# Norm sums inside the finishing loops, 39 routed steps with a shared half chunk, and rows turned one sub-step sooner

## The diff under test

- The bn_stats of the norms n1, n3, n5 and n7, and those of h (m1n), run inside the loop of the stage before, for the two tiles (or the one tile) that a step has just finished; aggregation and power (`rstd_of_rows`, `rms_of_rows`) follow at that stage's end. The addition of h to x moves into the loop of the self attention, two tiles at a time. Five norm stages and `add_h` go as stages.
- m1 has 39 steps in place of 40. Its sixth chunk holds the 64 remaining gate columns and the 64 remaining up columns side by side: one group of 6 matmuls in place of two; the down products of that chunk read 64 partitions.
- In all three gated feed-forwards the rows are turned at sub-step -4 in place of -3; in the routed ones the gather is issued at sub-step max(-10, -2 nh) in place of -7 (nh chunks: -10 for m1, -8 for m5) and the index copied at max(-11, -2 nh) in place of -8.

```diff
-PICK_STEPS = TOKENS * PICKED // STEP_ROWS + EXPERTS
+PICK_STEPS = TOKENS * PICKED // STEP_ROWS + EXPERTS - 1
 ...
-    for b in (n - 2, n - 1, n):
+    for b in range(n // 2 * 2 - 2, n + 1):
 ...
+def rstd_of_rows(nc, c, pool, pow_done, second=None):
+
+    def col(i):
+        return c.consts[:, i:i + 1].broadcast_to([P, TILES])
+    var = c.mv[:, :, 1]
+    out = c.rstd1 if second is not None else c.rstd
+    nc.gpsimd.tensor_tensor(c.tmp_a[:], var, col(0), ALU.add).then_inc(pow_done, 1)
+    pool.wait_ge(pow_done, 1)
+    nc.gpsimd.tensor_tensor(out[:], c.tmp_a[:], col(1), ALU.pow).then_inc(pow_done, 1)
+    if second is not None:
+
+        pool.wait_ge(pow_done, 2)
+        nc.gpsimd.tensor_tensor(c.tmp_a[:], out[:], out[:], ALU.mult).then_inc(pow_done, 1)
+        pool.wait_ge(pow_done, 3)
+        nc.gpsimd.tensor_tensor(c.tmp_a[:], c.tmp_a[:], var, ALU.mult).then_inc(pow_done, 1)
+        pool.wait_ge(pow_done, 4)
+        nc.gpsimd.tensor_tensor(c.tmp_a[:], c.tmp_a[:], col(second), ALU.add).then_inc(pow_done, 1)
+        pool.wait_ge(pow_done, 5)
+        nc.gpsimd.tensor_tensor(c.tmp_a[:], c.tmp_a[:], col(1), ALU.pow).then_inc(pow_done, 1)
+        pool.wait_ge(pow_done, 6)
+        nc.gpsimd.tensor_tensor(c.rstd[:], c.tmp_a[:], out[:], ALU.mult).then_inc(pow_done, 1)
+
+
+def rms_of_rows(nc, c, pool, pow_done):
+
+    def col(i):
+        return c.consts[:, i:i + 1].broadcast_to([P, TILES])
+    mean, var = c.mv[:, :, 0], c.mv[:, :, 1]
+    nc.gpsimd.tensor_tensor(c.tmp_a[:], mean, mean, ALU.mult).then_inc(pow_done, 1)
+    pool.wait_ge(pow_done, 1)
+    nc.gpsimd.tensor_tensor(c.tmp_a[:], c.tmp_a[:], var, ALU.add).then_inc(pow_done, 1)
+    pool.wait_ge(pow_done, 2)
+    nc.gpsimd.tensor_tensor(c.tmp_a[:], c.tmp_a[:], col(2), ALU.add).then_inc(pow_done, 1)
+    pool.wait_ge(pow_done, 3)
+    nc.gpsimd.tensor_tensor(c.rstd[:], c.tmp_a[:], col(1), ALU.pow).then_inc(pow_done, 1)
+
+
 ...
+            if a.norm_next is not None:
+                pool.wait_ge(var_done, TILES)
+            if a.norm_next == "layer":
+                rstd_of_rows(nc, c, pool, pow_done, a.second)
+            elif a.norm_next == "rms":
+                rms_of_rows(nc, c, pool, pow_done)
 ...
+            def next_norm(b, s):
+                if a.norm_next is None:
+                    return
+                for what, _, at, steps in a.jobs:
+                    if what[:4] != "proj" or at + steps != s:
+                        continue
+                    first, n = (b.count(2, 0), 2) if what == "proj" else (b.count(2, int(what[4])), 1)
+                    dve.wait_ge(done[what], b.count(1, 1))
+                    if a.norm_next == "rms":
+                        x_rows, h_rows = (x[:, bass.ds(first, n), :] for x in (c.x, c.h))
+                        nc.vector.scalar_tensor_tensor(out=x_rows, in0=h_rows, scalar=c.gates[:, a.add_gate:a.add_gate + 1],
+                                                       in1=x_rows, op0=ALU.mult, op1=ALU.add).then_inc(added, 1)
+                    of = c.h if a.norm_next == "rms" else c.x
+                    for t in range(n):
+                        tile = b.count(2, t) if n == 2 else first
+                        nc.vector.bn_stats(c.stats[:, tile, :], of[:, tile, :]).then_inc(stat_done, 1)
+
 ...
-                over_steps(dve, nu, (early, maxima, late, normed_rows, divide, probs_lo))
+                over_steps(dve, nu, (early, maxima, late, normed_rows, divide, probs_lo, next_norm))
             else:
-                over_steps(dve, nu, (maxima, early, late, divide, normed_rows, probs_lo, clip_bounds))
+                over_steps(dve, nu, (maxima, early, late, divide, normed_rows, probs_lo, next_norm, clip_bounds))
+            if a.norm_next is not None:
+                dve.wait_ge(stat_done, TILES)
+                for t in range(TILES):
+                    nc.vector.bn_aggr(c.mv[:, t, :], c.stats[:, t, :]).then_inc(var_done, 1)
 ...
+        hid = (nh - 1 if f.half else nh) * P
+        row = 2 * hid + (P if f.half else 0)
+        up_off, gate_off, both_off, down_off = 0, hid, 2 * hid, DC * row
+
+        def lanes(j):
+
+            return slice(P // 2, P) if f.half and j == nh - 1 else slice(0, P)
+
+        def gate_at(j):
+
+            return (slice(0, P // 2), slice(0, SEQ)) if f.half and j == nh - 1 else (slice(0, P), slice(SEQ, 2 * SEQ))
 ...
             def gather(b, s):
-                if s != -7:
+                if s != max(-10, -2 * nh):
 ...
-                steps = (0, 1, n_steps - 2, n_steps - 1)
+                steps = (0, 1, n_steps - 3, n_steps - 2)
 ...
-                for i, off in enumerate((gate_off, up_off)):
+                for i, off in enumerate((both_off - s * P,) if f.half and s == nh - 1 else (gate_off, up_off)):
                     for d in range(DC):
                         last = three_products(nc, c.bank[ring(b, s)][:, i * SEQ:(i + 1) * SEQ],
-                                              weight(b, d * 2 * hid + off + s * P, P),
+                                              weight(b, d * row + off + s * P, P),
                                               [x[:, d, :] for x in xt[b.off % 2]], d == 0, d == DC - 1)
 ...
-                                          [x[:, j, t * P:(t + 1) * P] for x in g[b.off % 2]],
-                                          weight(b, down_off + j * DIM, DIM), j == 0, j == nh - 1)
+                                          [x[lanes(j), j, t * P:(t + 1) * P] for x in g[b.off % 2]],
+                                          [x[lanes(j)] for x in weight(b, down_off + j * DIM, DIM)], j == 0, j == nh - 1)
 ...
             def turn(b, s):
-                if s != -3:
+                if s != -4:
 ...
-                nc.scalar.activation(silu[ring(b, s)][:], c.bank[ring(b, s)][:, 0:SEQ], ACT.Silu,
+                nc.scalar.activation(silu[ring(b, s)][lanes(s)], c.bank[ring(b, s)][gate_at(s)[0], 0:SEQ], ACT.Silu,
 ...
-                nc.vector.scalar_tensor_tensor(out=prod[ring(b, s)][:], in0=c.bank[ring(b, s)][:, SEQ:2 * SEQ],
-                                               scalar=1.0 / W_SCALE, in1=silu[ring(b, s)][:],
+                nc.vector.scalar_tensor_tensor(out=prod[ring(b, s)][lanes(s)], in0=c.bank[ring(b, s)][lanes(s), gate_at(s)[1]],
+                                               scalar=1.0 / W_SCALE, in1=silu[ring(b, s)][lanes(s)],
 ...
             def rows(b, s):
-                if s != -4 or routed:
+                if s != -5 or routed:
 ...
             def index(b, s):
-                if s != -8 or not routed:
+                if s != max(-11, -2 * nh) or not routed:
 ...
             def rows_lo(b, s):
-                if s != -3:
+                if s != -4:
 ...
+            def next_norm(b, s):
+                if s != nh + 3 or routed:
+                    return
+                dve.wait_ge(bank_free, b.count(1, 2))
+                for t in range(2):
+                    nc.vector.bn_stats(c.stats[:, b.count(2, t), :], c.x[:, b.count(2, t), :]).then_inc(stat_done, 1)
+
             dve.sem_inc(bank_free, 1)
-            over_steps(dve, nh, (update, products, lo, rows_lo, rows, index), n_steps)
+            over_steps(dve, nh, (update, products, lo, rows_lo, rows, index, next_norm), n_steps)
             if routed:
                 stats_of_loads(nc, c, dve, reloaded, stat_done)
+            else:
+                dve.wait_ge(stat_done, TILES)
+                for t in range(TILES):
+                    nc.vector.bn_aggr(c.mv[:, t, :], c.stats[:, t, :]).then_inc(var_done, 1)
 ...
-        e0 = ExpertWeights(nc, ctx, "l0e", dram["w_l0e"], 6)
+        e0 = ExpertWeights(nc, ctx, "l0e", dram["w_l0e"], 6, half=True)
 ...
-                attention(nc, c, Attention("a0", "cross16", w["l0x"], gate=0, add_mask=dram["mask_t"], biased=True), w["l0s"], e0)
+                attention(nc, c, Attention("a0", "cross16", w["l0x"], gate=0, add_mask=dram["mask_t"], biased=True,
+                                            norm_next="layer", second=2), w["l0s"], e0)
             if stage == 1:
-                norm_stats(nc, c, "n1", second=2)
-                a1 = Attention("a1", "self16", w["l0s"], affine=True, store="h+")
+                a1 = Attention("a1", "self16", w["l0s"], affine=True, store="h+", norm_next="rms", add_gate=4)
                 a1.norm_g, a1.norm_b = dram["l0_g1"], dram["zeros"]
 ...
-                    norm_rows_of_h(nc, c, "m1n")
-                    add_h(nc, c, "m1a", 4)
 ...
-                attention(nc, c, Attention("a2", "cross64", w["l1x"], gate=1, biased=True), None, e2)
+                attention(nc, c, Attention("a2", "cross64", w["l1x"], gate=1, biased=True, norm_next="layer"), None, e2)
             if stage == 3:
-                norm_stats(nc, c, "n3")
 ...
-                attention(nc, c, Attention("a4", "cross16", w["l2x"], gate=2, clip_mask=dram["mask_rows"], biased=True), None)
```

(50 more changed lines are left out.)

## What the kernel has to compute

```python
x = x + jnp.tanh(g_xattn[0]) * _L0_xattn_ref(_layernorm(x), ctx_1024, ctx_1024, mask, ...)
x = x + jnp.tanh(g_ffn[0]) * _L0_ffn_ref(_layernorm(x), ...)      # self attention, then 8 experts, top 2
x = x + jnp.tanh(g_xattn[1]) * _L1_xattn_ref(_layernorm(x), ctx_1024, ...)
x = x + jnp.tanh(g_ffn[1]) * _L1_ffn_ref(_layernorm(x), ...)      # int8 linear
x = x + jnp.tanh(g_xattn[2]) * _L2_xattn_ref(_layernorm(x), ctx_1024, ...)   # clipped scores
x = x + jnp.tanh(g_ffn[2]) * _L2_ffn_ref(_layernorm(x), ...)      # 8 experts choose 512 rows each
x = x + jnp.tanh(g_xattn[3]) * _L3_xattn_ref(_layernorm(x), ctx_1024, ...)   # attention + gated feed-forward
x = x + jnp.tanh(g_ffn[3]) * _L3_ffn_ref(_layernorm(x), ...)      # scaled linear

# first routed feed-forward, HIDDEN = 704 = 5.5 x 128
h = x + _attention(_rmsnorm(x, g1), wq, wk, wv, wo)
y = h + _moe(_rmsnorm(h, g2), w_router, wg, wu, wd)
eo = einsum('txh,xhd->txd', silu(xf @ wg[x]) * (xf @ wu[x]), wd)
```

## The kernel as it stood

| | |
|---|---|
| time, median of 3 | 4082.85 us (4076.45 to 4086.74) |
| the profiled execution's own time | 4082.77 us, its span 4081.0 us |
| TensorE (PE) busy | 3119.8 us, 76% |
| VectorE (DVE) busy | 2677.4 us, 66% |
| ScalarE (ACT) busy | 1882.9 us, 46% |
| GpSimd (POOL) busy | 1146.1 us, 28% |

### One profiled run, no edit

How to read it: one execution, slowest core, us unless ns; L and a number is a source line. 1 busy time by engine, 2 the same in 40 slices (tenths; PEclk the granted TensorE clock), 3 DMA queues, 4 the chain that set the end, 5 groups by cost and what they waited for, 6 DMA issues and landing times. The chain is left out here.

```text
span 4081.0 us, 97777 instructions
## 1 busy us (share of the span) xinstructions
PE 3119.8 (76%) x35196; PEld 2533.6 (62%) x35196; DVE 2677.4 (66%) x6240; ACT 1882.9 (46%) x5146; POOL 1146.1 (28%) x1081
## 2 busy tenths in 40 slices
PE   4887699992399999399994289952286399998993
PEld 3665577771278888388883167741165377777882
DVE  4777578776755555477776878868743577674556
ACT  3776577771133433255662067741022256663330
POOL 6882433323144444583002000012043500000000
PEclk9998799995599999699997599975598699998998
DMA  3441000002177776341000000011065100000001
GB/s 109 145 145 47 2 1 0 0 1 96 73 211 228 228 227 191 104 136 57 0 0 15 0 7 4 3 58 51 33 180 143 56 5 0 0 1 4 0 0 44
DMA packets 149152, 265.74 MB, mean 65 GB/s; under 512 B 14414, under 2 KB 98190, under 8 KB 148990
## 3 DMA queue, kind: packets, MB, share of 16 engines
q1 hardware_dynamic: 123246, 221.12, 16.6%
q0 software_dynamic: 25744, 42.45, 5.0%
HBM read 195.89 MB, written 67.63 MB: 65 GB/s over the span
## 5 line engine op out<-in xcount | busy, mean ns | idle before, releaser
L897 ACT CAST a_pT_hi<-bank 77x512 f16<-77x512 f32 (+1 forms) x704 | 412.6, 586 | 462.2 <-PE bank L736 458.9
L908 ACT ACTIVATE a_exp<-bank,a_shift 128x77 f32<-128x77 f32 (+1 forms) x2048 | 554.5, 353 | 34.5 <-DVE a_shift L1019 31.1
L1049 DVE TENSOR_TENSOR a_pT_lo<-bank,a_pT_hi 77x512 f16<-77x512 f32 (+1 forms) x704 | 478.5, 680 | 38.6 <-ACT a_pT_hi L897 32.7
L1019 DVE TENSOR_REDUCE a_shift<-bank 128x4 f32<-128x308 f32 (+2 forms) x576 | 314.1, 545 | 259.4 <-PE bank L413 119.9
L736 PE MATMUL bank<-ident,a_exp 128*77 128x128 f32 (+1 forms) x2816 | 467.6, 290 | 0.0
L391 POOL TENSOR_TENSOR norm_tmp<-mean_var,consts 128x32 f32<-128x32 f32 x8 | 1.9, 235 | 1208.0 <-DVEq L370 1208.0
L411 PE MATMUL bank<-a_v_hi,a_pT_hi 77*128 77x17 f16 (+2 forms) x2816 | 302.1, 180 | 39.0 <-DVE a_pT_lo L1049 38.5
L736 PEld LDWEIGHTS bank<-ident,a_exp 128*77 128x77 f32 (+1 forms) x2816 | 310.1, 148 | 32.4 <-issue 0.2
L413 PE MATMUL bank<-a_v_hi,a_pT_lo 77*128 77x17 f16 (+2 forms) x2816 | 298.2, 179 | 0.0
L412 PE MATMUL bank<-a_v_lo,a_pT_hi 77*128 77x17 f16 (+2 forms) x2816 | 297.9, 179 | 0.0
L1695 ACT ACTIVATE m_silu<-bank 128x256 f32<-128x256 f32 x304 | 116.8, 384 | 386.4 <-PE bank L413 381.2
(11 more groups left out here) (437 smaller groups left out, 10256.2 us busy)
## 6 DMA issues: line engine op xcount, KB each, us to landing
h_resident<-l0e_split SPq DMA_DIRECT2D x20, 1536.0 KB, 6.9
weights<-l0e_split SPq DMA_DIRECT2D x20, 1536.0 KB, 6.5
w_stage<-in_w_l0e SPq DMA_DIRECT2D x72, 256.0 KB, 2.9
l0e_split<-expert_split SPq DMA_DIRECT2D x72, 256.0 KB, 2.5
h_resident<-l2e_split SPq DMA_DIRECT2D x16, 1024.0 KB, 5.4
h_resident<-l0e_split SPq DMA_DIRECT2D x20, 768.0 KB, 4.7
weights<-l0e_split SPq DMA_DIRECT2D x20, 768.0 KB, 4.7
w_stage<-in_w_l2e SPq DMA_DIRECT2D x48, 256.0 KB, 2.9
```

The costliest lines, as they stand in the source:

```text
L897: nc.scalar.copy(pt[u % 2][0][0:kw, :], c.bank[2 + u % 2][0:kw, :]).then_inc(p_hi, 1)
L908: last = nc.scalar.activation(e[s % 2][:, i * w:(i + 1) * w], src[:, i * w:(i + 1) * w], ACT.Exp, bias=shift[:, s % 2, i:i + 1], scale=1.0)
L1019: nc.vector.tensor_reduce(shift[:, u % 2, 0:nh], src, AX.X, ALU.max, negate=True).then_inc(top_done, 1)
L1049: nc.vector.tensor_tensor(pt[u % 2][1][0:kw, :], c.bank[2 + u % 2][0:kw, :], pt[u % 2][0][0:kw, :], ALU.subtract).then_inc(p_lo, 1)
```

## Measured

Change in run time: +0.79%.

The changed kernel takes 4115.98 us (4115.88 to 4117.45, 3 runs) against 4082.85 us; the ratio is 1.0079, with a 95% interval of 1.0061 to 1.0097. It is slower by 33 us where 84 us less was forecast. The profiled execution took 4117.45 us, its span 4115.7 us.

The account below looks back on a forecast made before the run. The prediction took TensorE to bound the clipped attention and first routed feed-forward, and scatter-adds to pace the second. Its terms, 48 + 12.7 + 26 + 2 - 5 = 84 us saved, gave 3999 us, likely 3972 to 4036 us.

Parts of the forecast that it names:

- the moved norm sums: Norm stages and addition of h moved into loops: 68 us removed, less 5 us last rows and 15 us charge, 48 us saved.
- the shared sixth chunk: First routed feed-forward: the half chunk drops 6 of 108 matmuls, 0.67 us in each of 39 steps, 26 us saved.
- the earlier turn: Second routed feed-forward: TensorE already waits 43.9 us for gathers; turning sooner makes it wait sooner, 5 us charged.
- TensorE bounds: First routed feed-forward: TensorE busy 198.06 of 200 us sets the pace, at 0.112 us a matmul.
- One step fewer and the earlier gather: First routed feed-forward: one step fewer saves 12.7 us; the earlier turn and gather hide a few waits, 2 us.
- the 63 us that the forecast removed net of the last rows: Between stages: 68 us of norm sums, addition of h and barriers removed, less 5 us for the last step's own rows.
- the charge of a quarter: Loops receiving the moved sums: of 62 us moved VectorE work a quarter, 15 us, is charged as lost.
- TensorE bounds the clipped attention: Clipped attention: TensorE, busy 308 of 330 us, bounds the stage though VectorE is busy 281 us.
- strongest way to the other side: Whole kernel: scatter chain holds first feed-forward, moved VectorE work lands on the path, turn costs 43 us: 4112 us; slower 0.02.
- all moved VectorE work lands on the path: Loops receiving the sums, in the slower case: the whole 62 us of moved VectorE work adds to the time.

## Review

### Why the prediction was wrong

It forecast a kernel faster by 84 us; the changed kernel is slower by 33 us, with a ratio of 1.0079. The main cause of the slowdown is a term that the sum did not have: the second cross attention (64-wide heads) became 32 us longer because its loop came to lie elsewhere in TensorE's program. With that loop moved back the kernel was level with the kernel before, and not 84 us faster, because the two largest savings of the sum, 48 us for the moved norm sums and 26 us for the shared sixth chunk, gave nothing, and the earlier turn cost the second routed feed-forward 16 us in place of 5.

**The place of the loop, 32 us, not in the sum at all.** The change moved the TensorE instructions of the second cross attention. Its hardware loop has 1711 instructions. In the changed kernel the trace has 64 instruction packets of about 252 instructions in the stage in place of 20, 20.9 us in which TensorE waits for no tile, and a fall of the granted clock to half in five of the loop's six turns. With 246 satisfied waits given to TensorE ahead of it, which move the loop and compute nothing, the stage took 502.4 us in place of 536.6, with 20 packets, and the kernel 4081.0 us in place of 4116.0, level with the kernel before (4082.0 us). In all eight kernels the stage took 502 to 505 us with 20 packets, or 534 to 538 us with 64. By the count of the built programs the loop touched 7 blocks of 256 instructions in the first group and 8 in the second; in one kernel of the first group the count gives 8, where a begin one instruction later would give 7, so the number of blocks is a reading of the count and not measured. The Trainium skill, "Runtime: NRT & Kernel Launch", section "Instruction fetch mechanics", says that instructions come in blocks of 256, that TensorE holds 2048 of them, and that a taken branch out of a window of two blocks stops the engine. The trace agrees on the block (252 a packet) and on the stop; on the window it does not, since by that count a loop over 7 blocks ran here without further packets and only the one over 8 fetched again.

**One sixth chunk shared, forecast 26 us saved, measured 18 us lost.** In the changed kernel the first routed loop took 537.1 us; with the sixth chunk whole, and all else as changed, it took 519.1 us. The step that failed is that dropping 6 of 108 matmuls saves 0.67 us in each of 39 steps. The timeline of the changed kernel shows the down products (the second matrix product of a step) as they go from 128 rows to 64 and back:

```profile
1404.03 0.27 PE L431 MATMUL bank<-weights,m_g_hi 128*128 128x256 f16 x1
1404.14 0.27 PE L432 MATMUL bank<-weights,m_g_lo 128*128 128x256 f16 x1
1404.34 0.28 PE L430 MATMUL bank<-weights,m_g_hi 64*128 64x256 f16 x1
1404.46 0.27 PE L431 MATMUL bank<-weights,m_g_hi 64*128 64x256 f16 x1
1404.57 0.27 PE L432 MATMUL bank<-weights,m_g_lo 64*128 64x256 f16 x1
1404.77 0.28 PE L430 MATMUL bank<-m_xT_hi,h_resident 128*128 128x256 f16 x1
```

Starts are about 0.11 us apart within one height and 0.20 us where it changes, four times a step: nearly 0.4 us a step, some 14 us over 39 steps. The weight loads show what is lost: within one height the load of a matmul begins one matmul ahead of it, and at a change it begins only with its own matmul, after 0.21 us without a load:

```profile
1404.03 0.10 PEld L432 LDWEIGHTS bank<-weights,m_g_lo 128*128 128x128 f16 x1
1404.34 0.09 PEld L430 LDWEIGHTS bank<-weights,m_g_hi 64*128 64x128 f16 x1 [0.21 <-issue]
1404.35 0.10 PEld L431 LDWEIGHTS bank<-weights,m_g_hi 64*128 64x128 f16 x1
```

With those products over all 128 partitions the loop took 522.2 us in place of 537.1. The rest is that the matmuls left out became waiting: after the short group TensorE reaches the next group of up products (the first matrix product) sooner and stands there for the low halves of the activations, 0.62 us in the step shown here:

```profile
1411.91 0.27 PE L432 MATMUL bank<-m_xT_hi,h_resident 128*128 128x256 f16 x1
1412.81 0.28 PE L430 MATMUL bank<-m_xT_hi,weights 128*128 128x256 f16 x1 [0.62 <-DVE m_g_lo L1801]
```

These waits are 10.9 us in 200, about 0.7 us a step, as much as the six matmuls; with the chunk whole they were 0.4 us. The whole chunk's 519.1 us are even less than the 522.2 us of the 128-partition form, which has 6 matmuls fewer per step. So nothing that the short group leaves out was on the path, and the forecast's reading that TensorE bounds (198 of 200 us busy) was true of the loop before but not of the loop with 102 products.

**One step fewer and the earlier gather, right in direction.** With 39 steps, the earlier turn and the whole chunk the first routed loop took 519.1 us against 539.9: one step of 12.7 us and 8 us more, where 15 in all were forecast. No run tells what made the 8 us.

**The moved sums, forecast 48 us saved, measured about nothing.** The gaps between stages shrank by 59 us, near the 63 us that the forecast removed net of the last rows. What failed is the charge of a quarter, 15 us, for the VectorE work moved into the loops. With the sums put back into stages of their own, and the loop of the second cross attention lying well in both, the kernel took 4082.7 us against 4081.0 (ratios to the kernel before 1.0018 and 1.0006, intervals of about 0.0023 either way); so the saving lies between a loss of 8 us and a gain of 18. That TensorE bounds the clipped attention (308 of 330 us busy) hid that VectorE, in program order, stands between TensorE and its next transposes: the two bn_stats of a step come shortly before the copy of the stacked queries.

```profile
2454.64 0.74 DVE L1202 BATCH_NORM_STATS2 stats<-x_resident  x2
2455.30 0.46 DVE L1043 SCALAR_TENSOR_TENSOR a_clipped<-bank,a_clip_mask_u 128x308 f32<-128x308 f32 x1
2455.80 0.47 DVE L1047 TENSOR_REDUCE a_shift<-a_clipped 128x4 f32<-128x308 f32 x1
2456.19 0.68 DVE L1110 COPY a_qT_stack<-bank 128x512 f32<-128x512 f32 x1
```

TensorE's wait for that copy was 18.6 us with the sums and 10.1 us without. That stage grew by 17 us in the mean for 10.5 us of bn_stats. The first attention grew by about 12 us in the mean of eight traces, and TensorE's wait for the same copy rose there too, from 6 to 9 us in the three traces without the sums to 15 to 17 us in the five with them; before and after the change:

```profile
PE bank L793 <- DVE a_qT_stack L1082: 8.9, 15, 1.2
```

```profile
PE bank L821 <- DVE a_qT_stack L1110: 16.0, 14, 1.2
```

The second cross attention and the last feed-forward hid the sums wholly (502 to 505 us where its loop lay well, and 283 us, with and without).

**Turning sooner in the second routed feed-forward, forecast 5 us lost, measured 16.** The reason was right, the term was a third of its size. TensorE comes to the turn one sub-step sooner and waits there for the gather, and the products of the step in flight wait behind it: its waits for gathers are 49.1 us in the loop, where they were 32.6 before. With the turn, the gather and the index back in their places they were 32.6 us again and the loop took 200.9 us in place of 213.3, against 197.0 before; some 4 us of it stay unexplained, and which of the three edits it was is not told apart.

**What was luck.** The forecast's strongest way to the other side came to 4112 us, near the measured 4116.0, by another route: it had neither the place of the loop nor the changes of row count, and it charged the second routed feed-forward 43 us where 16 were measured. Only its assumption that all moved VectorE work lands on the path was borne out.

**What the rest of the change is worth.** With the chunk whole and the loop of the second cross attention lying well, the kernel took 4043.8 us, 0.9922 of the kernel before (0.9897 to 0.9946): 22 to 42 us faster, of the 84 forecast.

**What stays open.** The first attention took 343 to 352 us without the sums and 348 to 371 us with them, at granted clocks from 0.85 to 0.93; with its sums taken out it ran at 0.87, so the sums are not shown to be the cause of the lower clock, and their wait and the clock are not told apart in its length. The changed kernel's 370.5 us there is 12 us over the mean of five traces of the same stage. The kernel with the down products over 128 partitions took 35 us less than the changed one, where its loop explains 15, and the kernel with the whole chunk 37 us less than the one with only the waits, where its loop explains 20; whether that is the spread of the executions or a second cost of the 64-row products is not shown.

### What to carry to other kernels

A change to one stage moves the code of all later ones: count the instruction packets of each hardware loop before and after, and where they jump, with a wait on "issue" (for nothing that the profile shows) beside them, shift the loop before judging the change. A matmul left out saves its time only while TensorE is what the loop waits for, and a form with half the rows can cost more than the zeros that it avoids. Work moved from a gap between stages into a loop is paid in the order of the engine's program: look for what stands behind it, and at what waits for that, not at the engine's busy share.

### What the runs showed of the hardware

- TensorE's loop of 1711 instructions ran with 20 instruction packets of about 252 instructions for the whole stage in four kernels, and with 64 in the other four; the stage then took 534 to 538 us in place of 502 to 505.
- Matmul starts were 0.20 us apart, in place of about 0.11, each time that the stationary operand (the weights) went from 128 rows to 64 or back. The Trainium skill, "TensorE: Matmul & The Clock Gate", section "Step-by-step: what each phase is for", says of the load of the stationary operand that its row count doesn't matter, and that such loads are drawn ahead of running matmuls when their row groups don't conflict or when they go to the background buffer. The trace agrees on the row count: a load of 64 rows took 0.09 us and one of 128 rows 0.10, and starts are 0.11 to 0.12 us apart within either height. It agrees that loads are drawn ahead within one height; at a change the load was not drawn ahead, and why is not shown here.
- A fall of the granted clock to half for 3.4 to 6.8 us began 0.4 to 2.7 us after a standstill of TensorE of 2.5 to 2.8 us, in each turn of the loop that was fetched again (1826, 1894, 1962, 2031 and 2095 us).
